# A causal attention and mixture-of-experts kernel: the token scatters set one to a masked column, and the first turn of the experts' rows six columns later

## What was changed

`columns(0)[n % NCOL][3]` is true for a column with a causal mask. Such a column now issues one scatter; a column without one issues two, as before. Counted through, the 32 scatters lie in columns 10 to 33 instead of 10 to 25: one each in 10 to 15, two each in 16 to 19, one each in 20 to 27, two each in 28 to 31, one each in 32 and 33. The first four slots are loaded at column 34 instead of 26 (`SCATTERED`). With `XT0` at 35 the 12 turns are dealt evenly over columns 35 to 47 instead of 29 to 47. The gathers in the second batch stay one to a column.

```diff
 MID = GPB * NCOL
 SCATTER0 = 10
-XT0 = 29
+XT0 = 35
 
 def spread(start):
     out, m, n = {}, 0, start
     while m < TOPK * NT:
-        k = 2 if start < MID else 1
+        k = 2 if start < MID and not columns(0)[n % NCOL][3] else 1
         out[n] = list(range(m, min(m + k, TOPK * NT)))
         m += k
         n += 1
...
 SCATTERS, GATHERS = spread(SCATTER0), spread(MID)
 SCATTERED = max(SCATTERS) + 1
+assert SCATTERED < XT0
```

## What the kernel has to compute

```python
xn = _layernorm(x)
# attention
q, k, v = heads(xn @ W_q), heads(c_kv @ W_k_up), heads(c_kv @ W_v_up)     # c_kv = xn @ W_kv_down
scores = (q @ k.T + q_rope @ k_rope.T) / sqrt(8 + 32)
w = softmax(where(causal, -inf, scores))
attn = (w @ v) @ W_o
# experts
topv, topi = top_k(xn @ Wg.T, 2)
comb = scatter of softmax(topv) to the chosen experts
eo = (silu(xn @ W1 + b1) * (xn @ W2 + b2)) @ W3 + b3                       # per expert
out = x + attn + sum over experts of comb * eo
```

## Where the time went without the edit

| what | value |
|---|---|
| median of 3 runs | 428.93 us (426.16 to 430.74) |
| the profiled execution | 430.0 us, span 428.2 us, mean granted TensorE clock 0.948 |
| busy: TensorE, VectorE, ScalarE, GpSimd | 84%, 66%, 56%, 28% of the span |
| one scatter on GpSimd (L608), 32 of them | mean 988 ns, 0.3 us apart |
| one mask on GpSimd (L630), 64 of them | mean 637 ns |
| chain that ended last | TensorE 57%, VectorE 16%, issue 8%, DMA 6%, GpSimd 5%, ScalarE 5% |

### One profiled run, no edit

The page is one execution under the profiler, slowest core; times in us unless marked ns, Lnnn a source line. Parts: engine busy times, 40 slices in busy tenths (PEclk is TensorE's granted clock), DMA queues, the critical chain, the costliest instruction groups (busy, mean ns, idle before and its releaser), DMA issues.

```text
span 428.2 us, 7931 instructions
## 1 busy us (share of the span) xinstructions
PE 361.4 (84%) x2760; PEld 188.5 (44%) x2761; DVE 284.2 (66%) x599; ACT 238.5 (56%) x425; POOL 120.5 (28%) x149
## 2 busy tenths in 40 slices
PE   0999567959888988998688999998999999898795
PEld 0479223313423343344333888885533333332242
DVE  3787688786978777666265545456688888887011
ACT  1356086145545656776377534346566666574882
POOL 1000345000487584021002000002706626722201
PEclk9999769689988999999699999999999999999998
DMA  8959625530083037228410011122920740110100
GB/s 283 372 212 183 133 58 131 114 78 2 13 190 92 32 91 172 74 64 188 73 51 26 0 49 49 54 78 73 192 40 27 172 65 26 28 28 1 51 24 26
DMA packets 36135, 38.67 MB, mean 90 GB/s; under 512 B 3432, under 2 KB 27624, under 8 KB 35464
## 3 DMA queue, kind: packets, MB, share of 16 engines
q1 hardware_dynamic: 33768, 33.37, 32.1%
q0 software_dynamic: 2048, 4.20, 3.8%
q10 hardware_dynamic: 288, 0.69, 0.4%
HBM read 14.00 MB, written 11.67 MB: 60 GB/s over the span
## 4 chain that ended last, share of the span: by engine, by line
PE 57%; DVE 16%; issue 8%; DMA 6%; POOL 5%; ACT 5%; SPq 3%; DVEq 0%; POOLq 0%; ACTq 0%
PE ps L992 13%; PE ps L1040 8%; DVE maxima L1340 6%; PE ps L914 5%; DVE maxima L1345 5%; PE ps L869 5%; PE ps L924 4%; POOL xbuf L608 4%; PE ps L859 3%; ACT probs L758 3%; PE ps L860 2%; PE ps L861 2%; PE ps L915 2%; DMA stack_a<-rope_s 2%; SPq L461 2%
## 5 line engine op out<-in xcount | busy, mean ns | idle before, releaser
L758 ACT ACTIVATE probs<-ps 128x512 f32<-128x512 f32 (+1 forms) x304 | 163.5, 578 | 108.6 <-PE ps L1040 105.0
L1340 DVE TENSOR_REDUCE maxima<-ps 128x1 f32<-128x1024 f32 (+3 forms) x128 | 126.7, 1020 | 43.7 <-PE ps L917 42.7
L630 POOL TENSOR_SCALAR_AFFINE_SELECT probs<-probs 128x512 f32<-128x512 f32 x64 | 40.6, 637 | 232.4 <-ACT probs L758 232.3
L992 PE MATMUL ps<-probs,v_aug 128*9 128x512 f32 (+3 forms) x816 | 82.1, 480 | 8.8 <-ACT o_sb L717 5.4
L1040 PE MATMUL ps<-stack_b 122*128 122x512 f16 (+3 forms) x288 | 78.6, 334 | 0.0
L1345 DVE TENSOR_REDUCE maxima<-ps 128x2 f32<-128x256 f32 (+1 forms) x64 | 51.0, 823 | 21.0 <-PE ps L926 20.7
L914 PE MATMUL ps<-stack_b 120*128 120x512 f16 x96 | 37.9, 395 | 9.1 <-DVE maxima L1340 8.7
L691 ACT ACTIVATE silu<-ps,b_e,scales 128x256 f32<-128x256 f32 x48 | 24.5, 561 | 29.8 <-PE ps L861 29.8
L1286 DVE SCALAR_TENSOR_TENSOR hid<-ps,b_t,silu 128x256 f32<-128x256 f32 x48 | 21.0, 480 | 28.1 <-PE ps L869 24.2
L1040 PEld LDWEIGHTS ps<-stack_b 122*128 122x128 f16 x288 | 24.9, 99 | 25.2 <-ACT probs L758 10.6
L619 POOL DMA_INDIRECT y_in<-ybuf,rows_i x32 | 32.3, 1010 | 7.2 <-issue 7.2
(11 more groups left out here) (159 smaller groups left out, 457.8 us busy)
## 6 DMA issues: line engine op xcount, KB each, us to landing
stack_b<-rope_s SPq DMA_DIRECT2D x12, 512.0 KB
xbuf<-zeros SPq DMA_DIRECT2D x1, 3072.0 KB, 20.3
stack_b<-rope_s SPq DMA_DIRECT2D x12, 256.0 KB
xin<-xbuf SPq DMA_DIRECT2D x24, 128.0 KB, 2.2
ybuf<-xs SPq DMA_DIRECT2D x6, 512.0 KB, 3.2
raw<-w SPq DMA_DIRECT2D x2, 1024.0 KB, 8.8
qkbuf<-planes SPq DMA_DIRECT2D x2, 1024.0 KB, 5.5
stack_a<-rope_s SPq DMA_DIRECT2D x6, 256.0 KB, 7.4
```

The costliest lines, as they stand in the source:

```text
L630: pool.affine_select(out=p, in_=p, compare_op=ALU.is_ge, fill=0.0, base=0, pattern=[[0, G4], [1, PART]], channel_multiplier=-1).then_inc(m ...
L758: act.activation(probs[:, n % 3, j0:j0 + heads, at:BANK], bank(sbank[u], 0, heads * width).rearrange("p (j n) -> p j n", j=heads), ACT.Exp ...
L992: mm = pe.matmul(bank(b, a, z, p0=32 * j, p1=32 * j + HD + 1), v_aug[:, tile, G4 * (g % GPB) + j, :], probs[:, n % 3, j, a:z], start=(kt = ...
L1340: ins = dve.tensor_reduce(maxima[:, g % 2, j, i:i + 1], ps[:, b0 * BANK:b0 * BANK + (i + 1) * PART], AX.X, ALU.max)
```

## Timing with the edit

The edit cost 0.53% of the run time.

The changed kernel takes 431.59 us (median of 19 runs, 429.12 to 432.95) against 428.93 us: ratio 1.0053, 95% interval 1.0035 to 1.0071 (the quotient of the two medians is 1.0062). It is half a per cent slower. Its profiled execution took 432.12 us, with a span of 430.4 us and a mean granted clock of 0.948, the same clock as before.

The account below looks back on a forecast made before the run. The prediction took TensorE to bound columns 10 to 47, interrupted by mask waits and a wait for rows. It summed -2.8 + 5.3 = +2.5 us, +3 us with a little lost clock, giving 432 us, range 425 to 438 us.

Parts of the forecast that it names:

- -2.8 us of mask waits: Columns 20 to 27: with one scatter per masked column, nearly all of TensorE's four mask waits, 2.8 us together, come back.
- +5.3 us of a longer wait for rows: Column 38: its rows are issued behind the group load, so the wait begins two columns earlier, 4.9 to about 10 us.
- nothing for the moved turns: The four turns taken out of columns 30 to 35 come back behind the wait at about the same cost, which cancels.
- The scatters pushed into columns 28 to 33 are on nobody's path.: Columns 28 to 33: the scatters moved there by the thinner dealing are on nobody's path.
- A longer idle stretch may cost a little granted clock.: TensorE's longer idle stretch may cost a little granted clock, taking the sum from +2.5 to +3 us.

## Review

### Why the prediction was right, and which steps in it were not

The forecast was 432 us, slower by 3 us, from three terms: -2.8 us of mask waits, +5.3 us of a longer wait for rows, and nothing for the moved turns. The kernel measured 431.59 us against 428.93 us, ratio 1.0053. Direction and size hold. The two halves of the change, timed apart, come out near their terms: with the turns late and the scatters as before the kernel took 433.7 us (ratio 1.0118, about 5 us slower), and the thinner scatters give 2 to 3 us of that back. But within the 5 us the steps were not as forecast, and that the sum fits is partly luck: errors in them cancelled. (The stretches below run from the start of one column's mask on GpSimd to that of another's, each read from one trace of each kernel.)

**The main cause.** The late start puts the third turn behind the load of a whole group's stacks in SyncE's order, and it packs 12 turns into 12 columns. In the main these two are why columns 36 to 47 took 9.19 us more (40.60 to 49.79 us), 5.0 us of it in one wait, which grew from 4.9 to 9.9 us. The scatters and the absent turns had gained 7.68 us up to column 36. The load's place is what decides the sign: with it moved ahead of the rows, and nothing left out, the changed kernel took 423.81 us (ratio 0.9878 to the kernel before); with the load cut to 8 elements a row, the changed kernel and the kernel before took 421.81 and 421.71 us.

**"TensorE waits four times for a mask, 2.8 us together; nearly all comes back."** Right. In all the traces taken, columns 20 to 27 took 19.13 to 19.17 us with two scatters in every column (four kernels) and 16.30 us with one to a masked column (four kernels): 2.84 us.

**"The scatters pushed into columns 28 to 33 are on nobody's path."** Not quite. Against the kernel with late turns and the scatters as before, the changed kernel took 0.45 us longer from column 27 to 36 (24.05 and 24.50 us), so that 2.4 of the 2.84 us are left at column 36; and its wait for the rows was 9.9 us instead of 9.1 us: the late scatters put the first rows' loads beside the store that the group's load waits for, which took 2.04 us instead of 1.37 us.

**"The wait begins two columns earlier and ends at the same distance from the store: about 10 us."** Right for the wait, 9.9 us, with two errors that cancelled. TensorE ran dry 9.1 us after the transpose of the maxima (181.85 to 190.96 us) instead of 13.1 us (189.37 to 202.44 us), which is 4.0 us earlier where the forecast had 5.3 us (its own rows give 5.1 us from the end of that turn, 5.6 us from its start); and the rows came 19.0 us after it instead of 18.0 us, where the forecast had the same distance. About 0.9 us of that is the late scatters' hold on the store. That the small load waits behind the large one is shown by the rows' own times: 6.59 us from issue to landing here, 2.2 us in the median of all 24 such loads, and at most 2.5 us in this kernel with the group's load cut. The Trainium skill, "DMA: Bandwidth & Descriptors", section "Two DMAs through the same engine are not ordered", says that within one queue of one DMA engine descriptors start in order. The 6.59 us fit that; whether the order in the queue or the sharing of the engines makes them was not tested apart.

**"A longer idle stretch may cost a little granted clock."** Wrong in its sign, for the stretch behind the wait. There TensorE ran at half clock (1.2 GHz) for 5.5 us in the kernel before and for 3.5 us in the changed one; with the late turns alone it was 3.4 us behind a wait of 9.1 us. Windows of 1 us in the kernel before, the turn starting at 207.33 us (stretch, length; busy us and instructions of TensorE, its weight loads, VectorE, ScalarE, GpSimd; granted clock, DMA share, GB/s):

```profile
206.00:207.00 1.00, 0.00 (x0) 0.00 (x0) 0.00 (x0) 0.00 (x0) 0.00 (x0) 0.51 0.63 144
...
212.00:213.00 1.00, 1.00 (x10) 0.85 (x8) 1.00 (x1) 0.60 (x1) 0.00 (x0) 0.58 0.00 0
213.00:214.00 1.00, 1.00 (x7) 0.31 (x4) 0.29 (x2) 0.89 (x1) 0.00 (x0) 1.00 0.00 0
```

and in the changed kernel, the turn starting at 200.85 us:

```profile
203.00:204.00 1.00, 1.00 (x10) 0.13 (x8) 0.37 (x2) 0.60 (x1) 0.16 (x1) 0.50 0.83 236
204.00:205.00 1.00, 1.00 (x8) 0.31 (x5) 0.00 (x0) 0.00 (x0) 0.48 (x1) 0.81 0.08 17
205.00:206.00 1.00, 0.78 (x11) 0.44 (x8) 0.85 (x1) 0.40 (x1) 0.00 (x0) 1.00 0.00 0
```

So the whole price of the load grew by less than the wait. Cutting the load shortened columns 36 to 47 by 7.22 us in the kernel before (40.60 to 33.38 us) and by 10.17 us in the changed one (49.79 to 39.62 us): 3.0 us more, where the wait grew by 5.0 us and the forecast had 5.3 us. Of the 2 us between, about 1 us is the 2 us less at half clock (an estimate from these rows), and 1.2 us are waits for rows that the changed kernel keeps when the load is cut.

**"The four turns come back at about the same cost; that cancels."** This is the step that failed. Taking them out of columns 27 to 36 saved 2.55 us, 0.64 us each. With the group's load cut, so that the wait is out of the picture, running them in columns 36 to 47 cost 6.24 us, 1.56 us each. With the scatters left as before the two are 3.0 and 5.59 us, 0.75 and 1.40 us each. The forecast took the price of turns that leave some columns without one and applied it where every column has one. The turns' own work did not grow: TensorE was busy 2.87 us longer in columns 36 to 47, 0.72 us a turn. The rest of the 6.24 us is TensorE standing idle, 1.2 us of it for rows that came late even so. ScalarE, which copies every turn, is part of it: with each of the 12 copies of about 1.0 us done twice, and the load still cut, the changed kernel took 427.44 us instead of 421.81 us, so that about half of the added copying came through.

**A gain that the forecast did not have.** Columns 10 to 20 became 2.29 us shorter. The traces put it on VectorE and the clock, and show no wait of TensorE for a mask there in either kernel; it was not tested by itself. Around column 12 VectorE builds the expert table while GpSimd scatters. VectorE's timeline in the kernel before (start, us, what):

```profile
118.81 0.59 DVE L1234 TENSOR_SCALAR etab<-slot_f 128x26 int32<-128x26 f32 x2
119.33 0.86 DVE L1235 TENSOR_TENSOR slot_e<-pack,slot_f 128x208 f32<-128x208 f32 x1
120.22 1.02 DVE L1345 TENSOR_REDUCE maxima<-ps 128x2 f32<-128x256 f32 x2
```

and in the changed kernel:

```profile
119.09 0.26 DVE L1235 TENSOR_SCALAR etab<-slot_f 128x26 int32<-128x26 f32 x2
119.26 0.37 DVE L1236 TENSOR_TENSOR slot_e<-pack,slot_f 128x208 f32<-128x208 f32 x1
119.67 2.10 DVE L1346 TENSOR_REDUCE maxima<-ps 128x2 f32<-128x256 f32 x3
```

Counted from the mask of column 10 (112.67 and 112.95 us), the two operations end 0.8 us sooner. TensorE's wait for the maxima behind them is 1.26 us instead of 2.08 us, and TensorE kept its full clock there, where the kernel before fell to half (0.50 from 122 to 124 us; both fall to half once more at about 131 us). Part of the 2.29 us goes with the clock: columns 10 to 20 took 30.46 to 30.78 us in the four kernels with thin scatters and 31.07 to 32.97 us in the four with two in every column. The part that is left at full clock is 0.6 us: of the kernels that kept the full clock through columns 10 to 20, one with thin scatters took 30.46 us and one with two in every column 31.07 us.

**The balance.** By columns: -2.29 (10 to 20), -2.84 (20 to 27), -2.55 (27 to 36), +6.24 (crowded turns), +2.95 (the load's higher price) = +1.51 us. The forecast's +2.5 us, before its half microsecond for the clock, had the second term right, the moved turns too cheap by 3.7 us, the load too dear by 2.3 us, and lacked the first.

### What to carry to other kernels

When work is moved to a later stage, price it by what bounds that stage and by its density there; four turns that cost 0.64 us each where some columns had none cost 1.56 us each where they gave every column one. Before a start is moved, read the issuing queue in order of time: a small load that used to be ahead of a large one may now stand behind it, and a wait that begins two columns earlier is longer by those two columns, 4.0 us here. Where it does, moving the large load ahead was worth about 7.5 us here, as much as all that the change itself gained up to column 36.

### What the runs showed of the hardware

Short operations of VectorE took longer beside GpSimd's scatters and masks: 0.86 us instead of 0.37 us for a two-input `TENSOR_TENSOR`, 0.59 us instead of 0.26 us for a pair of `TENSOR_SCALAR`. The Trainium skill, "SBUF — State Buffer", section "Who interferes with whom", says that a VectorE instruction with two SBUF inputs contends with a GpSimd instruction that reads SBUF; the first pair of numbers fits that, beside a mask that started at 119.29 us. It was not tested by itself. Among the kernels with two scatters in every column the `TENSOR_TENSOR` took 0.86 us in the two where a mask had started 0.04 or 0.05 us before it. It took 0.36 us in the other two: in one no mask ran beside it, and in the other the mask started within 0.02 us of it, and the mask took 0.87 us instead of 0.65 to 0.67 us. The `TENSOR_SCALAR` pair took 0.59 or 0.71 us in all four, and 0.26 us in the four with thin scatters.

After a wait, TensorE's half clock lasted 5.5 us in one kernel and 3.5 us in another, and the longer wait had the shorter stretch behind it. Two further kernels go the same way: 3.4 us behind a wait of 9.1 us (late turns alone) and 5.7 us behind one of 3.5 us (the group's load moved ahead). In the kernel before the clock fell near the end of the wait (at about 206.0 us, the turn starting at 207.33 us); in the changed one it fell at about 194.1 us (0.57 in the window of 194 to 195 us), long ahead of the turn at 200.85 us.
